# Pairwise field products on one core: the weights of four groups loaded in slices of seven and eight rows

**Trace summary.** One profiled execution on the slowest core, in us unless ns is written; L12 is line 12 of the kernel. 1 busy time (PEld: TensorE's weight loads), 2 busy tenths in 40 slices (PEclk: granted clock), 3 DMA queues, 4 the chain that ended last, 5 costly groups with the idle time before them and its releaser, 6 DMA issues.

```text
span 1339.4 us, 13212 instructions
## 1 busy us (share of the span) xinstructions
PE 1271.5 (95%) x5504; PEld 655.8 (49%) x5504; DVE 1177.3 (88%) x1504; ACT 66.8 (5%) x65; POOL 0.7 (0%) x6
## 2 busy tenths in 40 slices
PE   7999999999999999999999999999999999999994
PEld 3555444545545544545554454545445444454552
DVE  5999888988988989899898998989988988998994
ACT  0000000000000000000000000000000000000000
POOL 0000000000000000000000000000000000000000
PEclk9999999999999999999999999999999999999997
DMA  9999999999999999999999999999999999999997
GB/s 393 423 431 432 425 431 427 421 433 426 421 429 425 419 429 425 424 424 410 432 423 419 426 421 424 425 419 423 419 419 433 425 425 426 398 428 420 417 408 337
DMA packets 39227, 562.89 MB, mean 420 GB/s; under 512 B 4480, under 2 KB 4864, under 8 KB 10496
## 3 DMA queue, kind: packets, MB, share of 16 engines
q1 hardware_dynamic: 34560, 528.50, 93.6%
q10 hardware_dynamic: 4608, 33.56, 6.0%
HBM read 41.94 MB, written 520.09 MB: 420 GB/s over the span
## 4 chain that ended last, share of the span: by engine, by line
PE 52%; DMA 40%; DVE 6%; issue 0%; ACT 0%; DVEq 0%
DMA out<-stage 40%; PE slot L249 29%; PE slot L257 21%; DVE stage L295 6%; PE slot L214 3%; DMA x_rows<-x 1%; ACT x_turned L192 0%; DVEq L293 0%; DVEq L107 0%
## 5 line engine op out<-in xcount | busy, mean ns | idle before, releaser
L295 DVE TENSOR_TENSOR stage<-slot,x_rows 128x512 f32<-128x512 f32 (+15 forms) x1504 | 1177.3, 853 | 145.9 <-PE slot L249 95.3
L249 PE MATMUL slot<-w,x_turned 64*128 64x512 f32 (+5 forms) x2624 | 1077.2, 538 | 39.8 <-DVE stage L295 38.2
L257 PE MATMUL slot<-w,x_turned 64*128 64x512 f32 (+3 forms) x2368 | 971.8, 540 | 0.6
L257 PEld LDWEIGHTS slot<-w,x_turned 64*128 64x128 f32 x2368 | 396.9, 189 | 415.4 <-DVE stage L295 260.6
L249 PEld LDWEIGHTS slot<-w,x_turned 64*128 64x128 f32 x2624 | 416.6, 188 | 217.1 <-DVE stage L295 165.1
L192 ACT ACTIVATE x_turned<-slot 128x1024 f32<-128x1024 f32 x64 | 65.5, 1023 | 1228.7 <-PE slot L214 1228.7
L214 PE MATMUL slot<-identity,x_rows 128*128 128x128 f32 x512 | 70.8, 282 | 8.7 <-DMA x_rows<-x 8.7
L214 PEld LDWEIGHTS slot<-identity,x_rows 128*128 128x128 f32 x512 | 55.5, 142 | 32.0 <-issue 28.2
L192 ACT ACT_TABLE_LOAD x1 | 1.3, 1283 | 1.2 <-PEq L316 1.2
L181 POOL TENSOR_SCALAR_AFFINE_SELECT identity<-identity 128x128 f32<-128x128 f32 x1 | 0.3, 292 | 0.2 <-POOL identity L179 0.2
L179 POOL MEMSET identity<- 128x128 f32 x1 | 0.2, 204 | 0.3 <-POOLq L316 0.3
## 6 DMA issues: line engine op xcount, KB each, us to landing
out<-stage SPq DMA_DIRECT2D x32, 3776.0 KB, 18.9
out<-stage SPq DMA_DIRECT2D x32, 3264.0 KB, 18.9
out<-stage SPq DMA_DIRECT2D x32, 2752.0 KB, 17.1
out<-stage SPq DMA_DIRECT2D x32, 2240.0 KB, 19.5
out<-stage SPq DMA_DIRECT2D x32, 1728.0 KB, 18.4
out<-stage SPq DMA_DIRECT2D x32, 1216.0 KB, 17.0
x_rows<-x ACTq DMA_DIRECT2D x32, 1024.0 KB, 12.0
out<-stage SPq DMA_DIRECT2D x32, 896.0 KB, 18.2
```

The lines of the kernel that those rows point to most:

```text
L249: done = nc.tensor.matmul(even_slot[:, col:col + cols], x_turned[0:EMBED, i // 2, :], w[0:EMBED, wcol:wcol + cols], start=True, stop=True)
L257: done = nc.tensor.matmul(odd_slot[:, col:col + cols], x_turned[EMBED:P, i // 2, :], w[EMBED:P, wcol:wcol + cols], start=True, stop=True)
L295: done = nc.vector.tensor_tensor(stage_of(k)[:, a:a + n], slot[:, col:col + n], x_rows[:, buffer, j * EMBED:j * EMBED + n], MULT)
```

**Timings so far.**

| | before |
|---|---|
| time, median of 3 (lowest to highest) | 1341.54 us (1341.4 to 1341.65) |
| the profiled execution's time | 1341.27 us |
| its span | 1339.4 us |
| TensorE matmuls busy | 1271.5 us (95%) |
| VectorE busy | 1177.3 us (88%) |
| ScalarE busy | 66.8 us (5%) |
| DMA | 562.89 MB, mean 420 GB/s |
| HBM written | 520.09 MB |
| chain that ended last | PE 52%, DMA 40%, DVE 6% |

**Computes.**

```python
PAIRS = np.array(list(combinations(range(NUM_FIELDS), 2)), dtype=np.int32)
v_i = feature_emb[:, PAIRS[:, 0], :]
v_j = feature_emb[:, PAIRS[:, 1], :]
proj = jnp.einsum('bpe,pfe->bpf', v_i, W)
return proj * v_j
```

**Change tried.** The weights of groups 6 to 9 lie side by side in `w` and `wt`; their loads have 608, 544, 480 and 416 KB, together 2048 KB, or 16 KB in each row. Instead of four loads of 128 rows, one for each group, they now come as row slices over all four groups' columns. SP loads rows 0 to 63 in twelve slices of 7, 7 and 2 rows, taken four rows apart, from each of four starting rows. GpSimd loads rows 64 to 127 in eight slices of 8 rows, also four rows apart, and before each of them it loads 8 rows of two elements into a tile that nothing reads. In the first tile TensorE waits for all the slices before the step that first uses one of these groups.

```diff
+def rows_by_seven(rows):
+    for b in range(4):
+        for n in range(0, rows // 4, 7):
+            yield b + 4 * n, min(b + 4 * (n + 7), rows)
...
+        unused = sbuf("unused", [8, 16])
...
+        SLICED = range(6, 10)
+        SLICED_COLS = slice(GROUP_START[SLICED[0]], GROUP_START[SLICED[-1] + 1])
+        LOWER_SLICES = list(rows_by_seven(P // 2))
+        lower_landed = sem("lower_landed")
+        upper_landed = sem("upper_landed")
+        unused_landed = sem("unused_landed")
...
             for g in sorted(range(GROUPS), key=lambda g: FIRST_STEP_OF_GROUP[g]):
+                if g == SLICED[0]:
+                    for first_row, end_row in LOWER_SLICES:
+                        sp.dma_start(w[first_row:end_row:4, SLICED_COLS],
+                                     wt[first_row:end_row:4, SLICED_COLS]).then_inc(lower_landed, 16)
+                if g in SLICED:
+                    continue
                 a, n = GROUP_START[g], GROUP_PAIRS[g] * EMBED
                 sp.dma_start(w[:, a:a + n], wt[:, a:a + n]).then_inc(w_landed[g], 16)
...
+            for n, first_row in enumerate((64, 65, 66, 67, 96, 97, 98, 99)):
+                pool.dma_start(unused[:, 2 * n:2 * n + 2], wt[0:8, 0:2]).then_inc(unused_landed, 16)
+                rows = slice(first_row, first_row + 29, 4)
+                pool.dma_start(w[rows, SLICED_COLS], wt[rows, SLICED_COLS]).then_inc(upper_landed, 16)
+            pool.wait_ge(unused_landed, 16 * 8)
...
-                        if FIRST_STEP_OF_GROUP[g] == p:
+                        if FIRST_STEP_OF_GROUP[g] == p and g in SLICED:
+                            pe.wait_ge(lower_landed, 16 * len(LOWER_SLICES))
+                            pe.wait_ge(upper_landed, 16 * 8)
+                        elif FIRST_STEP_OF_GROUP[g] == p:
                             pe.wait_ge(w_landed[g], 16)
```

**After the run.** Change in run time: +0.85%.

With the change the kernel took 1352.35 us, median of 6 (1351.59 to 1355.41), against 1341.43 us (1341.24 to 1341.65) before: 0.85% slower, ratio 1.0085, 95% interval 1.0073 to 1.0097, so clear of the noise. The forecast was 1338.0 us, with a range of 1334.8 to 1343.0.

What follows compares the result with a forecast made beforehand. The prediction took the kernel to be bound by its transfers, with one engine late: 1341.5 - 5.0 (that engine relieved) + 1.5 (lost at the start) = 1338.0 us, range 1334.8 to 1343.0.

Steps and rivals of the forecast that it cites:

- What bounds the kernel: Whole run: DMA engines full in every slice; from 93.9 us the waits come back each tile to a 17 to 18 us store.
- Where the rows would go: Weight loading: seven-row slices on seven engines, eight-row ones on the other eight; one engine carries none, two carry 12 rows.
- the sum: Whole run: 1341.5 - 5.0 + 1.5 = 1338.0 us.
- 5.0 us: Weight loading: one engine's share of the sliced groups, 128 KB at 26 GB/s, taken off if the spared engine is late.
- the forecast deal: Weight loading: one engine with no sliced rows, two with 12 rows, 2.5 us more, inside the 6 us to spare.
- That the move costs only its bytes: Weight loading: the same bytes are moved but dealt out differently; 128 KB per engine takes 5.0 us at 26 GB/s.
- 1.5 us aside for all losses: Start of run: about 1.5 us lost, as the first store issues only at 24.1 us and the first x shares engines.
- The late engine: Last 6 us: one engine behind the other fifteen holds back the stores; taken to be the one spared, saving 5.0 us.
- the gain of 3.5 us: Whole run: what was to be won, 5.0 us off the engine behind the others less about 1.5 us lost.
- The other side: Weight loading: the engine behind the others has 12 rows, 2.5 us more, giving 1344.0 us; chance of slower 0.14.

**Why the prediction was wrong.**

**What bounds the kernel: right.** Transfers do. In both kernels the DMA share is full almost throughout, and from the third batch tile on the chain comes back to a store of about 17 to 18 us in nearly every tile. What the loading lost is never made up: the chain's store of the third tile starts at 105.4 us instead of 93.9 us, 11.6 us later, and the whole run is 10.9 us longer (1352.35 against 1341.43 us).

**Where the rows would go: wrong, and this is the step that failed first.** The prediction let the slices of seven run on seven engines and the tiny transfers turn the slices of eight to the other eight, so that no engine had over 12 rows of 16 KB and one had none. The slices of eight ran on engines that the slices of seven also used. The packets of the first store can be linked, end to start, into sixteen chains, one for each engine. They end in groups of eight, one, five and two, the last 13.8 us behind the first, which fits 0, 8, 16 and 20 rows and not the forecast deal. The engine that the slices of seven spare still had its 8 rows, as before, so its work fell by nothing where the sum took off 5.0 us. The Trainium skill, DMA: Bandwidth & Descriptors, section "Why a DMA increments its semaphore by 16 and not by 1", has both rules: the turning cursor, which the prediction quoted, and an exception on trn2 by which GpSimd's queue gives some direct copies all sixteen engines with the rows dealt out from the first one, one each for up to sixteen rows. By that rule eight rows always fall to the first eight engines, and the groups of ends agree; the trace does not name engines.

**That the move costs only its bytes: wrong, and missing from the sum.** The sum priced a 16 KB row at 0.6 us wherever it was written and set only 1.5 us aside for all losses. GpSimd's slices write partitions 64 to 127. While they were in flight, from 6 to 26 us, 312 GB/s moved where 416 had; their packets took 957 ns, and those of an ordinary load beside them 388 ns instead of 281 ns. With the halves swapped, the same slices from the same queue but into partitions 0 to 63, packets took 611 and 281 ns, 421 GB/s moved between 6 and 20 us, and the kernel took 1346.5 us. So a cost hangs on which half a slice writes. The rows of `wt` that the slices read changed with the half, and no run parts the two, but with all 128 rows loaded at once both halves were read at the full 419 GB/s. The Trainium skill, SBUF — State Buffer, section "Door 1: The DMA port swizzle", puts partitions p and p + 32 on one port and p + 64 on another, four neighbours sharing one, and the Trainium skill, DMA: Bandwidth & Descriptors, section "The descriptor swizzle", has engines 0 to 7 write partitions 0 to 63 in a load of 128 rows, and engines 8 to 15 the others. By these rules the slices into 64 to 127 meet the other eight engines at their ports, and the trace agrees in kind: a 16 KB row took 611 ns with one writer to a port, 957 ns (these slices) and 1280 ns (64 rows in one load) with two, and 1719 ns for neighbouring rows, where up to four engines share a port.

**The main cause, then.** It is the shape of the slices: with the same bytes in loads of all 128 rows, GpSimd's queue and tiny transfers kept, the kernel took 1341.7 us, the time of before. Slices of few rows ran on few engines, whichever queue issued them, and they cost two things. About half of the 10.9 us, 5.9 us, is the interference at partitions 64 to 127: it goes when the halves are swapped. The other 4.9 us (1346.5 against 1341.6 us) stay with the uneven share, when the median packet takes no longer than before. Which engine's extra rows cost them is not shown. Two engines with 20 rows have 12 x 0.61 = 7.3 us more to move than before and start the first store late, while the eight without slices idle. But the late engine of the next paragraph has 8 rows more, an estimated 8 x 0.61 = 4.9 us, just what is lost; and in the sixteenth tile of the changed kernel the two heaviest end only 3.4 us behind the first engine, the late one 7.0 us. GpSimd's queue and the tiny transfers have no part: with the slices of eight on ScalarE's queue and no tiny transfers the kernel took 1351.9 us. Even shares alone do not save it either: with half loads of 64 and sixteen rows and 8 rows for each engine it took 1346.9 us, 5.4 us more than before. The split into 5.9 and 4.9 us rests on one run and on the two costs adding up.

**The late engine: seen rightly, guessed wrongly.** The prediction read from the last 6 us that one engine is behind the other fifteen, and bet that it is the one spared by slices of seven. It is behind in every kernel, and still by some 6 us at the end after the change. In the trace of before it falls back by about 0.6 us in each tile (its end in the tile's first store is 2.4 us behind the first engine's in the third tile, 3.7 us in the fifth, 7.0 us in the eleventh) and then stays there, which fits the others waiting for it through the ring of `stage`. After the change the engine that moves like this stands in the group of five (6.0 us behind the first in the second tile, 6.9 us in the sixth, while the other four fall from about 5 to between 3 and 4 us). So it is one with 16 rows and not the spared one, which stood alone at 7.3 us and was back at 0.4 us in the third tile. Even with the placement that was hoped for it would have carried 8 rows, the same as before, and the gain of 3.5 us had nothing to come from. That is read from linked packets; a run that relieves that very engine was not made, so whether it holds back the whole kernel is argued and not shown.

**The other side: right in kind, far too small.** The rival given was that the late engine is one with 12 rows, 2.5 us more, 1344.0 us. It has 16 rows instead of 8, an estimated 4.9 us more, and the interference comes on top: 1352.35 us.

**What to carry to other kernels.**

In a kernel bound by its transfers a load ahead of the steady state is paid in full, so its shape counts: here loads of all 128 partitions were the only ones that cost nothing, slices of few rows loaded a few engines, and 64 rows at once or slices of neighbouring rows brought the rate down to about 240 GB/s. When the DMA share is full and the GB/s are low, look at the time of single packets against their usual time before blaming a queue. And before dealing work out by engine, find out from a trace which engines a shape gets and which engine is late: here the ends of the first stores showed the groups, and the next tiles the late engine.

**What the runs showed of the hardware.**

- Sixteen engines full and far below 420 GB/s: 236 GB/s with slices of neighbouring rows, 241 GB/s with 64 rows in one load, against 408 to 437 GB/s with loads of 128 rows in the first 40 us.
- A 16 KB row took 611 ns (slices of eight into partitions 0 to 63), 957 ns (the same into 64 to 127), 1280 ns (64 rows in one load) or 1719 ns (slices of neighbouring rows), at the median.
- Slices of eight rows gave the same groups of ends from GpSimd's queue, with tiny transfers between, and from ScalarE's, without: 8, 1, 5 and 2 engines, the last 13.8 and 13.5 us behind.
- One engine loses about 0.6 us a tile (40 us) against the others in the first ten tiles. The page of the profile has a queue of instruction packets, 43 of them in the run, one about every 31 us:

```profile
q8 instruction: 43, 0.70, 0.2%
```

They took 0.93 us each at the median. If one engine served them all, that would be some 1.2 us in each tile, twice the lag seen. Whether they are its cause was not tested.
